# Pad rows zeroed by direct DMAs at register addresses in both layers, and 24 instead of 48 scatters in the second routing stage

**Profile.** The page is one execution under the profiler, slowest core; times in us unless marked ns, Lnnn a source line. Parts: engine busy times, 40 slices in busy tenths (PEclk is TensorE's granted clock), DMA queues, the critical chain, the costliest instruction groups (busy, mean ns, idle before and its releaser), DMA issues. The chain is left out here.

```text
span 1675.1 us, 37477 instructions
## 1 busy us (share of the span) xinstructions
PE 1459.9 (87%) x11608; PEld 1229.1 (73%) x11608; DVE 1154.6 (69%) x3281; ACT 790.7 (47%) x1631; POOL 786.4 (47%) x914
## 2 busy tenths in 40 slices
PE   4669999999999948999991536997999999997999
PEld 4635555555555528999991535886999999997998
DVE  7676666676666615777666944554888888875777
ACT  4326666566565535566652423554444444432222
POOL 1036666666666663555551276771444444441110
PEclk9999999999999988999995557998999999998999
DMA  5167666666667408888864422224667776633321
GB/s 154 69 180 196 175 189 179 176 184 185 177 176 196 137 29 251 248 252 252 249 196 146 147 92 71 88 88 148 210 219 214 218 218 211 220 118 97 85 85 57
DMA packets 190139, 275.58 MB, mean 165 GB/s; under 512 B 22944, under 2 KB 150176, under 8 KB 190048
## 3 DMA queue, kind: packets, MB, share of 16 engines
q1 hardware_dynamic: 168864, 227.42, 46.7%
q0 software_dynamic: 21184, 47.03, 8.3%
HBM read 193.29 MB, written 71.63 MB: 158 GB/s over the span
## 5 line engine op out<-in xcount | busy, mean ns | idle before, releaser
L784 POOL DMA_INDIRECT rows_out<-experts_y,experts_target x282 | 289.4, 1026 | 347.9 <-DVE experts_y L738 192.5
L1198 DVE TENSOR_REDUCE att_maxima<-att_bank_s 128x2 f32<-128x512 f32 (+1 forms) x384 | 257.1, 686 | 130.9 <-PE att_bank_s L939 130.7
L814 POOL DMA_INDIRECT rows_in<-xn,routing_slot x256 | 247.1, 965 | 124.8 <-issue 61.4
L605 PE MATMUL experts_y_ps<-experts_pack,experts_hT 128*128 128x128 f32 x2256 | 274.6, 275 | 0.0
L605 PEld LDWEIGHTS experts_y_ps<-experts_pack,experts_hT 128*128 128x128 f32 x2256 | 264.3, 192 | 0.0
L594 PE MATMUL experts_hid_ps<-experts_x_high,experts_w_high 128*128 128x256 f32 x844 | 251.8, 298 | 0.0
L594 PE MATMUL experts_hid_ps<-experts_x_low,experts_w_high 128*128 128x256 f32 x844 | 240.0, 284 | 0.0
L594 PE MATMUL experts_hid_ps<-experts_x_high,experts_w_low 128*128 128x256 f32 x844 | 239.6, 284 | 0.0
L1140 ACT ACTIVATE att_probs_a<-att_bank_t 128x512 f32<-128x512 f32 x256 | 152.7, 598 | 165.7 <-PE att_bank_t L968 165.4
L968 PE MATMUL att_bank_t<-member,att_k_dense 98*128 98x512 f32 x384 | 185.5, 485 | 2.0 <-ACT att_probs_a L1140 1.1
L935 PE MATMUL att_bank_s<-member,att_q_dense 96*128 96x512 f32 x384 | 171.5, 450 | 12.9 <-DMA member<-stacks 7.7
(11 more groups left out here) (193 smaller groups left out, 2934.5 us busy)
## 6 DMA issues: line engine op xcount, KB each, us to landing
experts_pack<-in_packs SPq DMA_DIRECT2D x70, 768.0 KB
experts_pack<-in_packs SPq DMA_DIRECT2D x71, 578.0 KB, 4.6
member<-stacks SPq DMA_DIRECT2D x256, 96.0 KB
experts_tok<-rows_in SPq DMA_DIRECT2D x141, 132.0 KB, 3.0
stacks<-att_parts SPq DMA_DIRECT2D x64, 256.0 KB
att_q_dense<-stacks SPq DMA_DIRECT2D x32, 384.0 KB
att_k_dense<-stacks SPq DMA_DIRECT2D x32, 384.0 KB
xnT<-route_xnT_now SPq DMA_DIRECT2D x16, 512.0 KB, 2.9
```

The lines of the kernel that those rows point to most:

```text
L605: last = nc.tensor.matmul(y_ps[j % 2][:, s, :], hT[j % 2][:, c, s * P:(s + 1) * P], wp(j)[:, o + c * D:o + (c + 1) * D], start=(c == 0), s ...
L784: nc.gpsimd.indirect_dma_start(rows_out, at, y[j % NY][:, s, :], None).then_inc(y_out[j % NY], 16)
L814: nc.gpsimd.indirect_dma_start(rows, at, row, None).then_inc(scattered, 16)
L1198: nc.vector.reduce_max(maxima[s % 2][:, t, members[0]:members[-1] + 1, g], bank_s[u % 3][:].rearrange("p (m k) -> p m k", m=len(members)), ...
```

**Old kernel.**

| | us |
|---|---|
| time, median of 3 (lowest, highest) | 1676.61 (1674.08, 1676.94) |
| profiled execution, its own time | 1676.83 |
| profiled execution, span | 1675.1 |
| last pad scatter of the first attention, start and length | 617.87, 0.95 |
| first transfer of the first expert stage leaves | 626.04 |
| first scatter of the second layer starts | 948.54 |
| last scatter of the second routing stage ends | 1009.39 |
| last pad scatter of the second attention starts | 1135.34 |
| VectorE's last instruction of the second attention ends | 1151.45 |
| SyncE's queue at a stage's start: one register load and transfer to the next | 1.2 to 1.3 |
| a load of 132 KB from `rows_in`, issue to landing (median) | 3.0 |

**Computes.**

```python
xn = _layernorm(x)
x = x + _L0_attn_ref(xn, ...)      # 16 heads, causal
      + _L0_ffn_ref(xn, ...)       # top 2 of 8 experts, 128 -> 512 -> 128, gelu
xn = _layernorm(x)
x = x + _L1_attn_ref(xn, W_qkv)    # one head of 128, no mask
      + _L1_ffn_ref(xn, ...)       # a shared expert and the top 2 of 7 experts, silu(gate) * up

def _L1_ffn_ref(x, ...):
    logits = flat @ router_w.T
    top_vals, top_idx = jax.lax.top_k(softmax(logits), 2)
    routed = sum over e of combine[:, e] * swiglu_e(flat)
    return shared(flat) + routed
```

**Patch.** The 2-D list of pad slots becomes a list of first pad rows, one for each expert and one for the spare rows. SyncE reads each from it into a register, behind its last load of an attention, and writes 256 zero rows there with one direct DMA: 9 in the first attention, 8 in the second, where GpSimd issued 18 and 16 scatters. SyncE then waits until they have landed. `EARLY`, the number of scatters in the second routing stage, goes from 48 to 24; the other 104 token scatters are issued in the second attention.

```diff
-        self.pad_slot = sb("pad_slot", [P, experts + 1, FT // P], I32)
-        self.pads = (experts + 1) * (FT // P)
+        self.pad_row = sb("pad_row", [1, experts + 1], I32)
...
-            chained(nc.vector.tensor_tensor(routing.pad_slot[:], taken[:].unsqueeze(2).to_broadcast([P, E + 1, FT // P]),
-                                            const[:, C_LANE:C_LANE + FT // P].unsqueeze(1).to_broadcast([P, E + 1, FT // P]), ALU.add))
+            chained(nc.vector.tensor_copy(routing.pad_row[:], taken[0:1, :]))
...
     def wait_for_all(pool):
-        pool.wait_ge(scattered, 16 * (TOP * TILES + routing.pads))
+        pool.wait_ge(scattered, 16 * TOP * TILES)
+
+    def zero_pads(sp, zeroed):
+
+        for e in range(routing.experts + 1):
+            r = sp.value_load(routing.pad_row[0:1, e:e + 1], min_val=0, max_val=rows.shape[0] - FT)
+            sp.dma_start(rows[bass.ds(r, FT), :].rearrange("(s p) d -> p s d", p=P),
+                         zero[:].unsqueeze(1).to_broadcast([P, FT // P, ROW])).then_inc(zeroed, 16)
+        sp.wait_ge(zeroed, 16 * (routing.experts + 1))
...
                 if live(a): store_parts(a)
+            zero_pads(sp, pads_zeroed)
             sp.wait_ge(max_in, 16 * BATCH)
...
-            everything = TOP * TILES + routing.pads
+            everything = TOP * TILES
...
-            scatter(pool, 4 * LAST, everything)
             scattered_all(pool)
...
-EARLY = TOP * 8 * 3
+EARLY = TOP * 12
...
             with sp.Fori(0, BATCH // 2 - 1) as r:
                 for p in range(2):
                     load(2 * r + (2 + p), p)
+            zero_pads(sp, pads_zeroed)
...
-            scatter(pool, EARLY, TOP * TILES + routing.pads)
+            scatter(pool, EARLY, TOP * TILES)
             scattered_all(pool)
```

More of the change, by code:

```diff
@@ L803, in scatter_of @@
 def scatter_of(nc, xn, rows, routing, scattered, zero):
-    pad_slot = routing.pad_slot[:].rearrange("p e s -> p (e s)")
     def scatter(pool, first, end):
@@ L811, in scatter @@
             t, k = divmod(n, TOP)
-            row, slot = (xn[:, t, :], routing.slot[k][:, t:t + 1]) if t < TILES else (zero[:], pad_slot[:, n - TOP * TILES:n - TOP * TILES + 1])
-            at = bass.IndirectOffsetOnAxis(ap=slot, axis=0)
-            nc.gpsimd.indirect_dma_start(rows, at, row, None).then_inc(scattered, 16)
+            at = bass.IndirectOffsetOnAxis(ap=routing.slot[k][:, t:t + 1], axis=0)
+            nc.gpsimd.indirect_dma_start(rows, at, xn[:, t, :], None).then_inc(scattered, 16)
     def wait_for_all(pool):
-        pool.wait_ge(scattered, 16 * (TOP * TILES + routing.pads))
-    return scatter, wait_for_all
+        pool.wait_ge(scattered, 16 * TOP * TILES)
[5 more added lines that the diff above has]
+        sp.wait_ge(zeroed, 16 * (routing.experts + 1))
+    return scatter, wait_for_all, zero_pads
 def causal_attention(nc, x, xnT, const, const_bf, w_q, w_k, w_v, b_qk, b_v, w_out, b_out, stacks, members,
-                     zeroed, routing, scatter, scattered_all):
+                     zeroed, routing, scatter, scattered_all, zero_pads):
     ident = const[:, C_ID:C_ID + P]
@@ L883, in causal_attention @@
             sem(n) for n in ("back_filled", "inv_ready", "otok_ready", "cols_filled", "cols_ready", "out_filled", "out_taken", "x_added"))
-        q_zeroed, k_ones_set, v_ones_set, b_wide_set, b_turned, b_all_set = (sem(n) for n in ("q_zeroed", "k_ones_set", "v_ones_set", "b_wide_set", "b_turned", "b_all_set"))
+        pads_zeroed, q_zeroed, k_ones_set, v_ones_set, b_wide_set, b_turned, b_all_set = (sem(n) for n in ("pads_zeroed", "q_zeroed", "k_ones_set", "v_ones_set", "b_wide_set", "b_turned", "b_all_set"))
         block = ctx.enter_context(nc.Block())
@@ L1294, in _, with attention @@
                 keep_causal(c, 1, 2)
-            scatter(pool, 4 * LAST, everything)
             scattered_all(pool)
-EARLY = TOP * 8 * 3
-def attention(nc, x, xnT, const, w_q, w_k, w_v, routing, scatter, scattered_all):
+EARLY = TOP * 12
+def attention(nc, x, xnT, const, w_q, w_k, w_v, routing, scatter, scattered_all, zero_pads):
     ident = const[:, C_ID:C_ID + P]
@@ L1324, in attention @@
                  "turned_ready", "probsT_ready", "o_ready", "inv_ready", "x_added")
+        pads_zeroed = sem("pads_zeroed")
         (qk_ready, qk_taken, v_ready, v_taken, s_ready, top_ready, minus_ready, probs_ready,
@@ L1551, in program @@
             parts = [layer.enter_context(nc.sbuf_tensor(f"att1_w{i}", list(a.shape), F32)) for i, a in enumerate(att1)]
-            scatter1, scattered_all1 = scatter_of(nc, xn, rows_in, routing1, scattered[1], zero)
+            scatter1, scattered_all1, zero_pads1 = scatter_of(nc, xn, rows_in, routing1, scattered[1], zero)
             def begin_scatters(pool, slots_ready):
@@ L1562, in program @@
                            results=(rows_out, routing0))
-            attention(nc, x, xnT, const, *parts, routing1, scatter1, scattered_all1)
+            attention(nc, x, xnT, const, *parts, routing1, scatter1, scattered_all1, zero_pads1)
         expert_tiles(nc, "experts1", NT1, const, packs1[0:E1], True, True, rows_in, rows_out, routing1, tag=TAGS[1])
```

**Outcome.** Run time went down by 1.5%.

The kernel after takes 1651.47 us (median of 3; 1650.92 to 1651.5) against 1676.61 us before: a ratio of 0.9853, 95% interval 0.9831 to 0.9876, 25.1 us faster. The profiled execution has a span of 1649.3 us against 1675.1.

The account below looks back on a forecast made before the run. The prediction took GpSimd, not TensorE, to hold back two of three stage ends that matter; 15.8 + 7.1 - 0.4 = 22.5 us saved gave about 1654 us, range 1649 to 1659.5.

Parts of the forecast that it names:

- End of the routing stage: Second routing stage: with 24 scatters GpSimd is done near 979, VectorE sets the end; 1009.4 - 993.6 = 15.8 us saved.
- the 5.0 us between GpSimd's last scatter and the attention's first load: End of the second routing stage: GpSimd's last scatter at 1009.4, first transfer at 1014.4, the gap taken as barrier and clearing.
- End of the first attention: First attention's end: four pad scatters behind GpSimd's addition and the wait for landing both go, 4.9 + 2.2 = 7.1 us.
- their landing: First attention's end: waiting for the last pad scatter to land, about 2.2 us of the 7.2 us gap, goes.
- the 5.0 us that were subtracted as clearing: First attention's end: 5.0 us of the 7.2 us gap before the next stage's load, taken as clearing that stays.
- nine pad DMAs on SyncE would be hidden: First attention: pad DMAs start at about 591, 1.26 us each and 3.0 us to land, ending near 606, hidden.
- End of the second attention: Second attention's end: no gain; GpSimd still ends 5 us before, SyncE's pads with 1 us margin; mean loss 0.4 us.

**Why the prediction was right, and where its terms were wrong.**

**Outcome and main cause.** Forecast were 1654 us and a range of 1649 to 1659.5; measured were 1651.47 us, 25.1 us less than before. The main cause is the end of the second routing stage: VectorE had finished at 993.6 us, but the stage was held by GpSimd and the attention's first load left at 1014.4. With 24 scatters in place of 48 that wait went from 20.8 to 1.1 us. With 48 scatters put back, and the pads left as direct DMAs, the kernel took 1666.14 us. The second cause is the end of the first attention, 8.5 us: with only the first layer's pads scattered by GpSimd again, the time from its last addition to the experts' first load went back from 3.6 to 12.2 us and the kernel took 1664.18 us. That the total was met within 2.5 us is partly luck, because errors of opposite sign nearly cancelled: two gains were 3.9 and 1.4 us larger than forecast, small gains of 3.9 us came unforecast, and a loss was 6.0 us larger.

**End of the routing stage: right mechanism, 15.8 us forecast, 19.7 measured.** The forecast was that with 24 scatters GpSimd is done before VectorE, which then ends the stage, and so it was. The step that failed took the 5.0 us between GpSimd's last scatter and the attention's first load for barrier and clearing, which would stay whoever ended the stage. Barrier and clearing take 1.1 us once VectorE ends it. The other 4 were GpSimd's: its closing instruction, which each engine passes before a barrier and which the views do not count as busy, let go only 4.2 us (1009.39 to 1013.62) after the last of 48 scatters.

**End of the first attention: right mechanism, 7.1 us forecast, 8.5 measured.** The forecast was that the four pad scatters behind the last addition (4.9 us) and their landing would go, and they did; of these the landing was mis-sized too (forecast 2.2, measured 1.4). But the 5.0 us that were subtracted as clearing contained GpSimd's release here too: 2.9 us from the landing to the release before, 1.3 us from the addition to the release after. From the release to the first load it was 2.9 us before and is 2.3 after; why these 0.7 us went too is open. The forecast that nine pad DMAs on SyncE would be hidden was right: they left from 591.0 to 601.0 and the attention ended at 612.6.

**End of the second attention: 0.4 us of loss forecast, 6.4 measured.** This was the real miss. The prediction put GpSimd's last scatter 5 us ahead of the attention's end (3.6 measured) and looked for a loss at SyncE's pads instead. It left out that GpSimd is released 10.0 us after the last of 104 scatters (1115.30 to 1125.34), while VectorE ended at 1118.88. The pads were not the cause: with them moved 76 us ahead of the end the gap was still 7.8 us and the kernel took 1652.26 us. Eight scatters fewer in this stage (32 in place of 24 ahead of it) took the gap from 8.0 to 1.6 us and the kernel to 1646.18 us. The trace of before held what was needed: nearly the same delay (9.6 us behind 96 scatters) was there, hidden by the 15 us between the last scatter and VectorE's end, and the gap of 5.0 us behind the 48 scatters of the routing stage was a hint that an engine lets go later than its last row shows.

**The parts do not add.** The pads alone gave 10.6 us and the 24 scatters alone nothing (1676.24 against 1676.77 us), together 25. With the pads still on GpSimd the second attention has 120 scatters at 1.26 us, which outlast its work: its closing gap became 21.8 us in place of 1.6, and these 20.2 us are about the 19.7 that the routing stage had won. Taking 16 pad scatters away from the second attention made the room into which 24 token scatters could move. The prediction treated both at once and so did not need this, but it never said that the 24 scatters pay only together with the pads.

**Not forecast: 3.9 us of small gains.** They are 1.3 us in front of the first attention's end, 1.6 us up to the second routing's end, 1.4 us in the second attention and a loss of 0.4 us behind it. The first two are not clear of what the same stretches differ by among the four kernels that share the new code there: 1.9 us in the first, 1.2 in the second. The third goes with the clock. Busy and clock tables of the second attention's start, before (first line, 5.6 to 15.6 us from its first load) and after (second, 6.7 to 16.7 us):

```profile
1020.00:1030.00 10.00, 7.92 (x31) 6.47 (x30) 5.46 (x17) 2.94 (x10) 7.56 (x9) 0.71 0.24 80
```

```profile
990.00:1000.00 10.00, 7.33 (x43) 5.89 (x42) 5.50 (x17) 4.33 (x14) 7.56 (x9) 1.00 0.26 85
```

The granted clock is 0.5 (1.2 GHz) at the start of both. After, it rises to full (2.4 GHz) at 990.0, 6.7 us behind the first load, and stays. Before, it rose at 1022.3, 7.9 us behind it, was back at half from 1025.8 to 1029.2 and full from there. TensorE had two short waits in these stretches in both kernels (0.9 and 1.2 us before, 1.5 and 1.2 after), so the waits alone do not explain the fall. With 48 scatters and direct pads the clock rose 6.7 us behind the first load as well, without a fall, and the attention was short (135.4 us). In the two other kernels that scatter the first layer's pads by GpSimd, both with 24 scatters in the routing stage, it rose 7.3 and 7.6 us behind, fell back once, and the attention was long (136.9 us). So it does not go with the number of scatters in the routing stage. In all three kernels with the fall the clock rose later behind the first load than in the others, which speaks for where the stage falls; that is argued and not tested.

**What to carry to other kernels.**

Read a stage's end on every engine by when it is released at the barrier, not by where its last row ends; for an engine that issues DMAs by software, look for the gap between its last issue and the next stage's start, and carry that gap along when work is moved onto it. When work moves from a stage where it shows into one where it hides, compare its end with the slack left there after all other changes, the release included: here eight scatters too many cost 6.4 us, and of the three splits tried (24, 32 and 48 scatters ahead of the attention) 32 was the fastest. Two changes can be complements, one making the room that the other fills, so measure them together and alone.

**What the runs showed of the hardware that was not expected.**

GpSimd's closing instruction behind a row of scatters grows with their number. This instruction is the one that each engine passes before a barrier. Records of the second attention, where GpSimd waits for the landing first, so that none of its data is in flight any more:

```
scatters in the stage     80     96     104    120
closing instruction us   6.58   7.88   8.54    0.62
per scatter us          0.082  0.082  0.082    -
```

The 96 and the 104 repeated to the last digit in two and three kernels. In the stage with 120 scatters GpSimd paused for 3.13 us before its 114th, and 0.62 / 0.082 = 7.6 scatters' worth was left at the end. The first attention fits: with 128 scatters its closing took 1.3 us beyond the addition, with 146 it took 2.76, which is 0.082 times 16 and 34, as if the count began again after 112. Other stages fit too. In the first attention GpSimd's pause before the 114th scatter is 4.0 to 4.4 us, where the same place in the steps around it has 3.0. The two expert stages issue 142 and 140 scatters of results, and their closing took 2.67 and 2.49 us in every kernel, 0.18 us for the two more. By these records some work of about 0.082 us for each scatter seems to be put off, and done either at the stage's end or in a pause before the 114th; this reading is inferred from the lengths alone. In the second routing stage, where GpSimd does not wait for the landing, the release came 3.3 to 3.5 us behind the last of 24 scatters, 2.9 behind 32 and 4.2 behind 48, which this rule does not give; what the work is, and what starts the count again, stays open and wasn't tried.
